# Cross-attention block on one core: the keys of each source from seven block products, the values stored unit by unit

**Trace summary.** How to read it: one execution, slowest core, us unless ns; L and a number is a source line. 1 busy time by engine, 2 the same in 40 slices (tenths; PEclk the granted TensorE clock), 3 DMA queues, 4 the chain that set the end, 5 groups by cost and what they waited for, 6 DMA issues and landing times.

```text
span 648.6 us, 10949 instructions
## 1 busy us (share of the span) xinstructions
PE 641.6 (99%) x3243; PEld 541.3 (83%) x3243; DVE 481.9 (74%) x909; ACT 372.7 (57%) x917; POOL 406.3 (63%) x322
## 2 busy tenths in 40 slices
PE   9999999999999999999999999999999999999997
PEld 7888888888888888888888888888888888878876
DVE  5752234668887888788878887888888788988866
ACT  4443323765576467555755575567556655666643
POOL 6556663585595459545854575467547758894686
PEclk9999999999999999999999999999999999999999
DMA  8958555787888787878777877787778787776602
GB/s 281 369 187 298 212 204 202 246 273 255 274 268 272 238 287 261 272 257 278 263 260 264 281 246 268 257 280 260 256 264 281 265 271 263 268 260 230 209 31 88
DMA packets 97163, 162.10 MB, mean 250 GB/s; under 512 B 9168, under 2 KB 50384, under 8 KB 96080
## 3 DMA queue, kind: packets, MB, share of 16 engines
q1 hardware_dynamic: 96816, 161.00, 72.9%
q10 hardware_dynamic: 288, 0.39, 0.2%
HBM read 108.81 MB, written 52.56 MB: 249 GB/s over the span
## 4 chain that ended last, share of the span: by engine, by line
PE 96%; DMA 1%; issue 1%; DVE 1%; SPq 1%; ACT 0%; ACTq 0%; DVEq 0%
PE bank L1820 25%; PE bank L1622 24%; PE bank L1746 21%; PE bank L1785 13%; PE bank L1678 6%; PE bank L1896 2%; PE bank L1655 1%; PE bank L1801 1%; PE bank L1845 1%; DMA p_low<-p_park 1%; PE bank L1632 1%; PE bank L1864 1%; PE bank L1639 1%; PE bank L1837 0%; PE bank L1805 0%
## 5 line engine op out<-in xcount | busy, mean ns | idle before, releaser
L673 POOL TENSOR_TENSOR p_low<-p_low,p_high 128x1024 fp32r<-128x1024 f32 x64 | 153.8, 2403 | 156.1 <-ACT p_high L826 156.1
L1820 PE MATMUL bank<-wo_pair,oT 128*128 128x512 f32 x720 | 176.2, 392 | 0.3 <-POOL wo_pair L709 0.3
L977 ACT ACTIVATE prob<-bank,nmax 128x256 f32<-128x256 f32 x256 | 119.0, 471 | 71.1 <-DVE nmax L1359 66.0
L1820 PEld LDWEIGHTS bank<-wo_pair,oT 128*128 128x128 f32 x720 | 131.1, 189 | 25.7 <-POOL wo_pair L709 1.1
L1622 PEld LDWEIGHTS bank<-kg,qT 128*128 128x128 f32 x768 | 107.9, 190 | 9.5 <-issue 0.2
L1359 DVE TENSOR_REDUCE nmax<-bank 128x2 f32<-128x512 f32 x128 | 87.4, 685 | 37.6 <-PE bank L1622 37.0
L1622 PE MATMUL bank<-kg,qT 128*128 128x256 f32 x768 | 111.5, 282 | 0.0
L1379 DVE STREAM_TRANSPOSE p_turned<-prob 128x512 f32<-128x512 f32 x128 | 90.1, 705 | 25.9 <-ACT prob L977 19.7
L826 ACT ACTIVATE oT<-bank 128x512 fp32r<-128x512 f32 x64 | 38.4, 600 | 111.9 <-DVE bank L1393 111.8
L1746 PE MATMUL bank<-xT,wq_ring 128*128 128x512 f32 x336 | 82.8, 392 | 0.0
L703 POOL TENSOR_TENSOR wq_ring<-raw_a,wq_ring 128x512 fp32r<-128x512 f32 x42 | 54.5, 1297 | 26.2 <-ACT wq_ring L826 26.2
(11 more groups left out here) (132 smaller groups left out, 959.1 us busy)
## 6 DMA issues: line engine op xcount, KB each, us to landing
p_park<-p_turned SPq DMA_DIRECT2D x64, 512.0 KB, 3.6
p_low<-p_park SPq DMA_DIRECT2D x64, 512.0 KB, 5.2
kg<-k_park SPq DMA_DIRECT2D x64, 256.0 KB, 3.0
vg<-v_park SPq DMA_DIRECT2D x64, 256.0 KB, 3.5
raw_a<-in_Wq SPq DMA_DIRECT2D x32, 256.0 KB, 4.7
v_park<-stage SPq DMA_DIRECT2D x8, 1024.0 KB, 4.5
raw_b<-in_Wo SPq DMA_DIRECT2D x32, 256.0 KB, 4.3
k_park<-stage SPq DMA_DIRECT2D x8, 1024.0 KB, 3.9
```

The costliest lines, as they stand in the source:

```text
L673: nc.gpsimd.tensor_tensor(part, part.bitcast(fp32), p_high[:, :].rearrange("p i c q -> p (i c q)"), ALU.subtract).then_inc(p_lo, 1)
L977: ins = nc.scalar.activation(prob[:, p, j], s_bank[p][:, j * KEYS:(j + 1) * KEYS], ACT.Exp, bias=nmax[:, p, j:j + 1], accum_out=esum[:, t ...
L1820: last = nc.tensor.matmul(wo_bank[:, :], oT[:, s, h, :], wo_pair[:, w, h, :], start=((s, w) == TERMS[0] and h == 0), stop=((s, w) == TERMS ...
```

**Timings so far.**

- time, median of 3 runs: 651.09 us (650.96 to 652.28)
- the profiled execution: its own time, its span: 650.49 us, 648.6 us
- granted TensorE clock, mean: 0.999
- busy: TensorE, VectorE, ScalarE, GpSimd: 641.6, 481.9, 372.7, 406.3 us
- DRAM traffic: 162.1 MB, mean 250 GB/s
- stores of values and of keys: 8 of 1024 KB each, median 4.5 and 3.9 us from issue to landing

**Task.**

```python
def _L0_xattn_ref(latents, context, Wq, Wk, Wv, Wo):     # 32 heads of 128, 4 KV heads
    hidden_states = jnp.concatenate([context, latents], axis=1)
    q = (latents @ Wq).reshape(b, q_len, N_KV_HEADS, N_GROUPS, HEAD_DIM)
    k = (hidden_states @ Wk).reshape(b, kv_len, N_KV_HEADS, HEAD_DIM)
    v = (hidden_states @ Wv).reshape(b, kv_len, N_KV_HEADS, HEAD_DIM)
    scores = jnp.einsum('bqhgd,bkhd->bhgqk', q, k) * scale
    attn = jax.nn.softmax(scores.astype(jnp.float32), axis=-1).astype(q.dtype)
    out = jnp.einsum('bhgqk,bkhd->bqhgd', attn, v)
    return out.reshape(b, q_len, N_HEADS * HEAD_DIM) @ Wo
...
x = x + _L0_xattn_ref(_layernorm(x), ctx_4096, Wq, Wk, Wv, Wo)
x = x + _L0_ffn_ref(_layernorm(x), ...)    # routed scales around a product with sign(weight)
```

**Change tried.** The keys of a source are the product of Wk (two by two blocks of 256 by 256) and the source, turned (two by two blocks of 256 by 512). The change computes each by the seven-product scheme. Each product has two heads, each of six 512-column matmuls. GpSimd makes four sums of blocks of Wk and four of x; VectorE four of the context. Each sum is split into high and low parts. The products are added in fourteen VectorE additions for each source, out of PSUM banks, some with a copy by ScalarE in between; then eight results for each source are split and stored. Values and keys are stored in 32 stores of 512 KB; a stage slot holds one unit instead of two, and the chunks that are contiguous in DRAM are 1 KB. Loads of x's batches 5 to 7, the context's batch 7, Wk and later inputs are issued between the stores. The layout of keys in DRAM and in SBUF changes, and the score matmuls read them through a permuting pattern. The input scales go through a buffer of their own, and the first queries use four PSUM banks.

```diff
-        k_park = nc.dram_tensor("k_park", (G, P, B, 2, KEYS), fp32).ap()
-        v_park = nc.dram_tensor("v_park", (G, P, B, 2, KC, P), fp32).ap()
+        k_park = nc.dram_tensor("k_park", (G, P, B, KC, 2, P), fp32).ap()
+        v_park = nc.dram_tensor("v_park", (G, P, B, KC, 2, P), fp32).ap()
...
-            stage = sb(pre, "stage", [P, SLOTS, G * 2 * KC * P], f32r)
+            wk_left = sb(pre, "wk_left", [P, 4, 2, 2, 2 * P], f32r)
+            stage = sb(pre, "stage", [P, SLOTS, G * 2 * P], f32r)
+            x_full = sb(pre, "x_full", [P, B, D])
+            s1_keys = sb(pre, "s1_keys", [P, 2, 2 * P])
...
-            kg = sb(att, "kg", [P, 2, 2, KEYS], f32r)
-            vg = sb(att, "vg", [P, 2, 2, KC, P], f32r)
+            kg = sb(att, "kg", [P, 2, KC, 2, P], f32r)
+            vg = sb(att, "vg", [P, 2, KC, 2, P], f32r)
...
         vk_bank = proj_bank + [av_bank, wo_bank]
-        v_stage = [stage[:, i].rearrange("p (g s c k) -> p g s c k", g=G, s=2, c=KC) for i in range(SLOTS)]
-        k_stage = [stage[:, i].rearrange("p (b s j c k) -> p b s j c k", b=HALF, s=2, j=QB, c=KC)
-                   for i in range(SLOTS)]
+        q_bank = [av_bank, wo_bank] + proj_bank
+        v_stage = [stage[:, i].rearrange("p (g s k) -> p g s k", g=G, s=2) for i in range(SLOTS)]
+        k_stage = [stage[:, i].rearrange("p (b s k) -> p b s k", b=HALF, s=2) for i in range(SLOTS)]
...
+        wk_raw = [raw_b[:, 2 * k:2 * k + 2, 2 * P * m:2 * P * (m + 1)] for m, k in BLOCKS]
+        k_raw = [wk_raw[R11], wk_raw[R12], wk_raw[R11], wk_raw[R21], wk_raw[R22], s1_keys[:, :, :],
+                 wk_raw[R12]]
+        k_left = [wq_ring[:, i] for i in range(3)] + [wk_left[:, i] for i in range(4)]
+        k_bank = [s_bank, proj_bank, t_bank, [av_bank, wo_bank], s_bank, t_bank, proj_bank]
+        y_block = y[:, :, :].rearrange("p a (b n) -> p (a b) n", b=2)
+        t_made = {"T1c": full_block(craw, 0, 0), "T2c": full_block(craw, 1, 1),
+                  "T3c": full_block(craw, 0, 1), "T4c": y_block,
+                  "T1x": full_block(x_full, 0, 0), "T2x": full_block(x_full, 1, 1),
+                  "T3x": full_block(x_full, 0, 1), "T4x": full_block(x_full, 1, 0)}
+        t_place = {"T1c": c_block(0, 1), "T1x": c_block(0, 0),
+                   **{f"T{i + 2}{source}": x_sum[:, i] for i in range(3) for source in "cx"}}
+        C_SPLITS, X_SPLITS = ("T1c", "T4c", "T2c", "T3c"), ("T2x", "T3x", "T4x", "T1x")
+        k_right = [[c_block(0, 0), c_block(1, 0), x_sum[:, 0], x_sum[:, 1], x_sum[:, 2], c_block(0, 1),
+                    c_block(1, 1)],
+                   [x_block(0, 0), x_block(1, 0), x_sum[:, 0], x_sum[:, 1], x_sum[:, 2], c_block(0, 0),
+                    x_block(1, 1)]]
+        k_out = [(proj_bank[h], f"c11_{h}", h, 0) for h in range(2)] + [
+            (s_bank[h], f"c21_{h}", 2 + h, 0) for h in range(2)] + [
+            (t_bank[0], "c22_0", 2, 1), (proj_bank[0], "c12_0", 0, 1), (proj_bank[1], "c12_1", 1, 1),
+            (t_bank[1], "c22_1", 3, 1)]
+        K_ADDS = ("c11_0", "c11_1", "u2_0", "u2_1", "u3_0", "u3_1", "c21_0", "c21_1", "u4_0", "c22_0",
+                  "u4_1", "c22_1", "c12_0", "c12_1")
...
+            after = {0: ("x5", "c7"), 1: ("x6",), 2: ("x7",), 3: ("wk",), 5: ("rest",), 7: ("wq",)}
+            for n, (b, kc) in enumerate(v_units):
+                sp.wait_ge(proj_lo, n + 1)
+                sp.dma_start(v_park[:, :, b, kc].rearrange("g p s k -> p g (s k)"),
+                             words(v_stage[n % SLOTS]).rearrange("p g s k -> p g (s k)")
+                             ).then_inc(parked[n % SLOTS], 16)
+                for what in after.get(n, ()):
+                    if what == "wk":
+                        sp.dma_start(raw_b[:, :, :], wk.rearrange("(c p) n -> p c n", p=P)
+                                     ).then_inc(wk_in, 16)
+                    elif what == "wq":
+                        sp.wait_ge(wv_lo, HC)
+                        for i in range(4):
+                            load_block(0, i, wq_in)
+                    elif what == "rest":
+                        sp.dma_start(scales_raw[:, :, :], cs).then_inc(scales_in, 16)
+                        sp.dma_start(gateT[:, :, :], gate_t).then_inc(gate_in, 16)
+                        sp.dma_start(bias_b[:, :], ffn_b.rearrange("(a n) -> a n", a=1).broadcast_to((P, D))
+                                     ).then_inc(bias_in, 16)
+                    else:
+                        {"x": load_x, "c": load_c}[what[0]](int(what[1]))
+            for source in range(2):
+                for e, (_, _, g, half) in enumerate(k_out):
+                    slot = e % SLOTS
+                    sp.wait_ge(proj_lo, keys(source, e))
+                    sp.dma_start(k_park[g, :, half * HALF:(half + 1) * HALF, source].rearrange(
+                        "p b s k -> p b (s k)"), words(k_stage[slot]).rearrange("p b s k -> p b (s k)")
+                        ).then_inc(parked[slot], 16)
+                    if (source, e) == (0, 2):
+                        sp.wait_ge(wk_lo, PRODUCTS)
+                        for h in range(QH):
+                            load_wo(0, 0, h)
...
+            sp.wait_ge(parked[0], 16 * 8)
+            load_k(0)
+            load_k(1)
+            sp.wait_ge(parked[1], 16 * 8)
+            load_v(0)
+            load_v(1)
...
+            def x_sums():
+                pool.wait_ge(xt_lo, B)
+                b11, b12, b21, b22 = (full_block(x_full, k, n) for k in range(2) for n in range(2))
+                for i, (out, left, right) in enumerate(((b11, b12, b11), (b12, b22, b12), (b22, b22, b11),
+                                                        (b21, b21, b22))):
+                    if i:
+                        pool.wait_ge(x_summed, i)
+                    nc.gpsimd.tensor_tensor(out, left, right, ALU.subtract).then_inc(x_summed, 1)
+            def x_sum_rest(i):
+                name = X_SPLITS[i]
+                pool.wait_ge(ts_hi, len(C_SPLITS) + i + 1)
+                place = t_place[name]
+                nc.gpsimd.tensor_tensor(by_batch(place[:, LO]), by_chunk(t_made[name]),
+                                        by_batch(place[:, HI]), ALU.subtract).then_inc(xts_lo, 1)
...
+                copy(x_full[:, b], t_bank[b % 2][:, :]).then_inc(xf_ready, 1)
...
             def v_half(n):
-                b, kc = v_units[n]
-                if b >= SLOTS and kc == 0:
-                    act.wait_ge(parked[b % SLOTS], 16 * (b // SLOTS))
+                if n >= SLOTS:
+                    act.wait_ge(parked[n % SLOTS], 16 * (n // SLOTS))
                 act.wait_ge(proj_ready, n + 1)
-                copy(v_stage[b % SLOTS][:, :, HI, kc, :],
+                copy(v_stage[n % SLOTS][:, :, HI, :],
...
+            def t_half(i):
+                name = (C_SPLITS + X_SPLITS)[i]
+                if name == "T1c":
+                    act.wait_ge(c_summed, 1)
+                    act.wait_ge(proj_ready, v_units.index((B - 1, 0)) + 1)
+                elif name == "T4c":
+                    act.wait_ge(c_summed, 4)
+                    act.wait_ge(cts_lo, 1)
+                elif name in ("T2c", "T3c"):
+                    act.wait_ge(proj_ready, 2 * B)
+                elif name == "T2x":
+                    act.wait_ge(x_summed, 3)
+                    act.wait_ge(pile_ready, 4)
+                elif name == "T3x":
+                    act.wait_ge(pile_ready, 6)
+                elif name == "T4x":
+                    act.wait_ge(x_summed, 4)
+                    act.wait_ge(proj_ready, keys(0, 3))
+                else:
+                    act.wait_ge(pile_ready, 2)
+                copy(by_batch(t_place[name][:, HI]), by_chunk(t_made[name])).then_inc(ts_hi, 1)
...
+            def k_copy(source, h):
+                act.wait_ge(pile_ready, 6 * source + h + 1)
+                if source == 0:
+                    act.wait_ge(cts_lo, len(C_SPLITS))
+                else:
+                    act.wait_ge(k_added, added(0, f"c22_{h}"))
+                copy(q_tmp[:, 0, h], k_bank[0][h][:, :]).then_inc(k_copied, 1)
+            def k_half(source, e):
+                bank_, name, _, _ = k_out[e]
+                act.wait_ge(k_added, added(source, name))
+                act.wait_ge(parked[e % SLOTS], 16 * (4 + 2 * source + e // SLOTS))
+                copy(k_stage[e % SLOTS][:, :, HI].rearrange("p b (j r) -> p b j r", j=QB),
+                     bank_[:, :].rearrange("p (b r j) -> p b j r", b=HALF, j=QB)).then_inc(proj_hi, 1)
...
+            def k_add(source, name):
+                what, h = name.split("_")
+                h = int(h)
+                first, second = q_tmp[:, 0, h], q_tmp[:, 1, h]
+                if what == "c11":
+                    dve.wait_ge(proj_ready, keys(source, h))
+                    dve.wait_ge(k_copied, 2 * source + h + 1)
+                    out, left, right = k_bank[1][h][:, :], k_bank[1][h][:, :], first
+                elif what == "u2":
```

(232 more changed lines are left out.)

138 lines of the change are left out of this document (83 added, 55 removed).

**After the run.** Slower: a run takes 0.69% more time than it did.

| | before | after |
|---|---|---|
| time, median | 651.03 us (650.43 to 652.28, 4 runs) | 655.47 us (655.21 to 656.65, 4 runs) |
| span of the profiled execution | 648.6 us | 653.4 us |
| TensorE matmuls, busy | 3243, 641.6 us | 3219, 638.9 us |

The ratio is 1.0069, with a 95% interval of 1.0056 to 1.0081: the changed kernel is slower by 0.7%, where 0.7% less was forecast.

What follows compares the result with a forecast made beforehand. TensorE, busy 99% of the span, was taken to set the end: 651.1 us, less 5.4 for 24 matmuls gone, plus 0.6 for hand-over and stores, gives 646.3 us, range 645.2 to 649.4.

Steps and rivals of the forecast that it cites:

- the 24 matmuls less: Key stage: 168 matmuls for 192; the 24 that go, at 0.227 us each, save 5.4 us, all on the path.
- the hand-over from the values to the keys: At about 53 us, the tightest place: third context sum split at about 58 us, when TensorE wants it at 58.5.
- have some 25 us for it: Key stage, GpSimd: four sums and four rests of x, eight times 2.4 us, stay ahead of the second source.
- Its count of VectorE's work: Key stage: 28 adds of a PSUM bank beside 16 halves, 44 x 0.69 = 30 us in 38 us.
- the value stage is unchanged: Before the keys: no change counted beyond the key stage and the 0.6 us; the rest is called unchanged.
- the forecast's allowance: 0.6 us set against the gain, for the hand-over at about 53 us and stores in 1 KB pieces through smaller slots.
- The forecast's strongest rival: 768 score matmuls, reading keys in 32-word runs, slow by a tenth: 9 us back, about 655 us; slower overall 0.07.

**Why the prediction was wrong.**

**Main cause of the measured outcome.** The change makes VectorE and GpSimd subtract out of SBUF at the same time, and each holds up the other. The keys now come from seven block products for each source, whose operands are sums of blocks. In the stretch in which VectorE makes the low parts of the sums of the context, GpSimd makes the sums of x. VectorE's four subtractions took 3.42, 2.14 and twice 3.07 us; with GpSimd held back until they were done, by one added wait, they took 1.21, 1.23 and twice 1.22 us, and the kernel 650.41 us in place of 655.47. That is 5.1 us, more than the 4.4 us by which the changed kernel is slower than the one before. The late sums cost twice: TensorE stood still for 5.8 us ahead of its third key product, and came back at a granted clock of 0.50, so that twelve matmuls took 4.52 us in place of 2.72. The Trainium skill, "SBUF — State Buffer", section "Who interferes with whom", states a rule that fits: a VectorE instruction with two SBUF inputs contends with a GpSimd instruction that reads SBUF, and one with at most one SBUF input does not, unless it runs in one of VectorE's two-port modes. The traces agree, in that the subtractions with one input in PSUM stayed at 0.68 us under the same GpSimd instructions.

**The step that the 24 matmuls less are worth 5.4 us: right in its price.** The key product groups go at 2.72 us for twelve wherever nothing stops them. Five edits together (GpSimd's sums of x held back, the norms' steps and x's high part moved ahead, the rest of the scales and two high parts moved back) brought the kernel to 646.60 us, 4.5 us below the one before. Its key stage took 39.2 us against 43.5 us; 168 matmuls without a pause would take 38.1, and the other 1.1 us are what is left of two short waits. So 4.5 us were measured, and the full 5.4 us is the pace worked out.

**The step that the hand-over from the values to the keys holds, with the third sum of the context split at about 58 us, when TensorE wants it at 58.5: wrong, and this is the step that failed.** It was ready at 66.5 us. With GpSimd's sums of x held back it was ready at 61.9 us, so 4.6 of the 8.5 us are the holdup between the two engines; the rest is the late start and the late value stage below, and VectorE work that was not counted. The forecast gave no lengths for its 58 us. It treated GpSimd's sums of x as work on an engine with time to spare ("have some 25 us for it"), which they are for GpSimd, and not for VectorE beside it. Its count of VectorE's work (28 adds and 16 halves at 0.69 us) had neither the four sums of the context nor their four low parts nor the rest of the scales. These instructions took 21 us in the changed kernel (with the eight at 1.21 us each, as when nothing holds one up, and the scales at 1.6, an estimate gives 11 us), and VectorE had less than 1 us of free time between 41 and 66 us. Even with all five edits the third sum was ready 5.8 us after the key stage began, not 4.9. The forecast took off 0.6 us for this and for the stores together; the gap was 5.8 us, and the low clock behind it cost 1.8 us.

**The chain also started late, which the forecast did not look at.** GpSimd's sums of Wk stand ahead of the small steps that make the scale of the norms of batches 6 and 7. VectorE began the norm of batch 6 at 39.87 us; in the kernel before it did at 36.31. With those steps moved ahead of the sums of Wk the kernel took 653.65 us, 1.8 us less, and its third product started 1.8 us earlier: the smaller part.

**The step that the value stage is unchanged: wrong by 2.2 us.** It ended at 55.28 us in place of 53.10. ScalarE's new copy of the whole of x stands ahead of the high part that TensorE waits for, and delays TensorE by 0.47 to 0.50 us at each of three early batches of x, 1.46 us in all by 40 us. With the two copies swapped TensorE was back at 38.55 us where the kernel before had 38.54. The rest of the 2.2 us are the late norm of batch 7 (0.4 us) and the late low part of x's last batch (0.3 us). That low part is now a subtraction out of SBUF, where the kernel before read x from PSUM: it took 1.07 us beside GpSimd, where it had taken 0.69. Swapped alone, the copies gave 0.5 us, within the noise: TensorE then waited 0.8 us for the late norms, and ran longer at the low clock behind the gap.

**The stores in small pieces and the later loads: no cost in the value stage, 0.4 us in the key stage.** With the copies swapped, the norms' steps moved and GpSimd's sums of x held back, stores by unit and all, the key stage began at 53.15 us where it was 53.10 before. In the changed kernel VectorE waited 0.5 us in all for batches of x (0.4 before), and ScalarE's waits ahead of the staged values were for TensorE and not for a store. Among the keys it waited 3.8 us for a store to free a stage slot, and TensorE's second source paused 0.4 us behind that; with only the norms' steps moved that pause was 1.0 us. In the runs with GpSimd's sums of x held back TensorE lost nothing there. So this part of the forecast's allowance had a reason.

**The forecast's strongest rival had nearly the measured time (about 655 us) by luck, and the wrong cause.** It had the score matmuls slowed by reading the keys in runs of 32 words. The 768 of them take 282 ns in the mean in both kernels and start 0.12 us apart in both (twelve in 1.44 us before and 1.43 us after), and everything from the first query to the end takes 552.0 us in both.

**What stays open.** The two short waits in the kernel with all five edits, 1.1 us in all with what follows them, were not taken apart further. How much time VectorE's holdup before 55 us cost, beside GpSimd's sums and low parts of Wk, was not tried by itself; there the same kind of subtraction took 2.31 us, and 1.21 us in a moment when GpSimd was at its small steps. Even with the sums of x held back and the norms' steps moved, the first low part of a context sum took 2.31 us beside the last low parts of Wk. That the two engines hold each other up at shared ports is read from which instructions slow down; no trace shows the ports themselves.

**What to carry to other kernels.**

Before work is put on an engine "with time to spare", list for VectorE and GpSimd which large instructions of the same stretch work out of SBUF, those of VectorE with both inputs there above all: for those, add the two engines' times instead of letting them run side by side. Fewer matmuls pay only if every operand that they need is there in time, so walk the longest chain of new small work instruction by instruction in the queue's order, from where it can first start; and count a gap of several us on TensorE with the low clock that follows it (here 5.8 us and 1.8 us). Where a new instruction is put ahead of an old one in a queue, ask who waits for the old one.

**What the runs showed of the hardware.**

- VectorE's subtraction of 1024 columns out of SBUF took 1.21 us with GpSimd idle, and GpSimd's 2.40 us beside VectorE instructions that read a PSUM bank (four of them in 9.86 us). Side by side VectorE's took 3.07 us and GpSimd's 3.27 us each, so a pair took 3.3 us where one after the other they would take 3.6: nearly no overlap. "SBUF — State Buffer" of the Trainium skill, section "SBUF: two separate sides", calls the shared pair of ports an exclusive lock that the first one holds for its whole instruction; the pace of 3.3 us comes near to that, and does not quite reach it.
- An instruction of VectorE with a single tensor out of SBUF was held up too: the norm (128x512, two scalars) took 0.54 us with GpSimd idle or at small steps and 1.42 us beside GpSimd's subtraction of 512 columns. The kernel before has one such norm too, of 1.41 us. Whether it runs in a two-port mode no trace shows.
- The granted clock was still 1.00 with waits of 1.1 us on TensorE, and fell to 0.50 in the gap of 5.6 us, and behind one of 3.9 us as well (0.55 from 65 to 68 us with the norms' steps moved). In the changed kernel it was at 0.50 from 64 to 70 us, the last 3.5 us of them with TensorE at work again.
